# The shift of the exponentials and the queries' high part: two short ScalarE jobs put at the head of a step

## The diff under test

The shift moves from VectorE's list to ScalarE's: `shift_range` becomes an activation (Identity, with a tile `ln_range` as bias, filled once by GpSimd). In a step ScalarE's list was exp 0, exp 1, split 0, split 1, queries' high part, exp 2, exp 3. It becomes shift 0, queries' high part, exp 0, exp 1, split 0, shift 2, split 1, exp 2, exp 3. `neg_max` and `p_bias` lose their padding to two columns.

```diff
+            pool.memset(ln_range[:, :], LN_RANGE16).then_inc(s_pool, 1)
...
-                act.activation(prob[:, t, :], sc[:, t, :], ACT.Exp, bias=p_bias[:, t, 0:1],
+                act.activation(prob[:, t, :], sc[:, t, :], ACT.Exp, bias=p_bias[:, t:t + 1],
                                scale=-1.0, accum_out=p_sum[:, i % 2, t:t + 1]).then_inc(s_exp, 1)
+
+            def shift_range(i, t):
+
+                act.wait_ge(s_masked, i * TILES + t + 2)
+                if i:
+                    act.wait_ge(s_exp, (i - 1) * TILES + t + 2)
+                act.activation(p_bias[:, t:t + 2], neg_max[:, t:t + 2], ACT.Identity, bias=ln_range[:, 0:1])\
+                    .then_inc(s_bias, 1)
...
             for i in range(1, STEPS):
+                shift_range(i, 0)
+                if 2 <= i <= STEPS - B + 1:
+                    q_high(i + 2, (i - 2) % B)
                 exp(i, 0)
                 exp(i, 1)
                 split_high(i, 0)
+                shift_range(i, 2)
                 split_high(i, 1)
-                if 2 <= i <= STEPS - B + 1:
-                    q_high(i + 2, (i - 2) % B)
                 exp(i, 2)
                 exp(i, 3)
...
-            def shift_range(i, t):
-
-                dve.wait_ge(s_masked, i * TILES + t + 2)
-                if i:
-                    dve.wait_ge(s_exp, (i - 1) * TILES + t + 2)
-                dve.tensor_scalar(p_bias[:, t:t + 2, 0], neg_max[:, t:t + 2, 0], LN_RANGE16, None, ALU.add)\
-                   .then_inc(s_bias, 1)
...
                 mask_scores(i, 0)
                 mask_scores(i, 1)
-                shift_range(i, 0)
                 mask_scores(i, 2)
                 mask_scores(i, 3)
-                shift_range(i, 2)
                 invert(i - 1)
                 if 2 <= i <= STEPS - B + 1:
                     q_low(i + 2, (i - 2) % B)
```

More of the change, by code:

```diff
@@ L78, in xattn_moe @@
         base = (nc.sbuf_base + 31) // 32 * 32
-        (ident, one16, ident16, zeros16, cols, stats, mv, rs, shift, tmp, pick16, ones, range_v, neg_max, p_bias, p_sum, p_rinv,
+        (ident, one16, ident16, zeros16, cols, stats, mv, rs, shift, tmp, pick16, ones, range_v, neg_max, p_bias, ln_range, p_sum, p_rinv,
          ), top = lay(base, [
@@ L85, in xattn_moe @@
             ("pick16", [P, E], F16), ("ones", [P, P], F32), ("range_v", [P, 8], F32),
-            ("neg_max", [P, TILES, 2], F32), ("p_bias", [P, TILES, 2], F32), ("p_sum", [P, 2, TILES], F32),
+            ("neg_max", [P, TILES], F32), ("p_bias", [P, TILES], F32), ("ln_range", [P, 1], F32), ("p_sum", [P, 2, TILES], F32),
             ("p_rinv", [P, 2, TILES], F32),
@@ L111, in xattn_moe @@
         (squares,), _ = lay(v_base, [("squares", [P, INNER], F32)])
+        print("slack", nc.sbuf_top - 2 * E * FF * 4 - raw_base)
         assert raw_base <= nc.sbuf_top - 2 * E * FF * 4
@@ L517, in evac_tokens @@
                                    scale=cols[:, 2 * part:2 * part + 1]).then_inc(s_kvT, 1)
-            act.wait_ge(s_pool, 9)
+            act.wait_ge(s_pool, 10)
             act.activation(tmp[:, 1, 0:1], ident[:, 0:1], ACT.Sqrt).then_inc(s_table, 1)
@@ L579, in _ @@
                     split_high(0, n)
+                elif what == "b":
+                    shift_range(0, n)
                 elif what == "x":
@@ L706, in three @@
                 return pe.matmul(o, a_lo, b_hi, start=False, stop=stop, skip_group_check=skip)
-            pe.wait_ge(s_pool, 9)
+            pe.wait_ge(s_pool, 10)
             for g, (w, loaded) in enumerate(((wkv_s, s_wk), (wkv_s, s_wk), (wq_s, s_wq), (wq_s, s_wq))):
@@ L1147, in mask_scores @@
                                                 mask_add[:, i % B, :], -SCALE, -LEAST, ALU.add, ALU.min,
-                                                neg_max[:, t, 0:1]).then_inc(s_masked, 1)
-            def shift_range(i, t):
-                dve.wait_ge(s_masked, i * TILES + t + 2)
-                if i:
-                    dve.wait_ge(s_exp, (i - 1) * TILES + t + 2)
-                dve.tensor_scalar(p_bias[:, t:t + 2, 0], neg_max[:, t:t + 2, 0], LN_RANGE16, None, ALU.add)\
-                   .then_inc(s_bias, 1)
+                                                neg_max[:, t:t + 1]).then_inc(s_masked, 1)
             def invert(i):
@@ L1205, in _ @@
                     mask_scores(0, n)
-                elif what == "b":
-                    shift_range(0, n)
             turned = [[ps[:, bank, j * P:(j + 1) * P] for j in range(4)] for bank in (Q_BANK, INV_BANK)]
```

## What the kernel has to compute

```python
xn = layer_norm(x, g_x, b_x)            # the context
ln = layer_norm(latents, g_l, b_l)      # the tokens
q = einsum('bnd,de->bne', ln, Wq)
kv = einsum('bnd,de->bne', concatenate([xn, ln], axis=1), Wkv)
k, v = split(kv, 2, axis=-1)            # q, k, v are then split into 16 heads
sim = einsum('bhid,bhjd->bhij', q * scale, k)
sim = where(full_mask, sim, max_neg)
attn = softmax(sim, axis=-1)
out = einsum('bhij,bhjd->bhid', attn, v)
out = layer_norm(out.reshape(b, m, INNER) @ Wout, g_o, b_o)
x = x + out
x = x + ffn(layernorm(x))               # 64 experts, 8 a token, and a shared one
```

## The kernel as it stood

| what | value |
|---|---|
| time, median of 3 runs | 454.85 us (454.28 to 456.02) |
| the profiled execution's own time | 453.71 us |
| its span in the trace | 451.7 us |
| PE busy | 363.7 us (81%) |
| DVE busy | 302.0 us (67%) |
| ACT busy | 263.8 us (58%) |
| POOL busy | 269.5 us (60%) |
| DMA queue q1 | 40.78 MB, 50.2% of 16 engines |

### Its profile

One profiled execution on the slowest core, in us unless ns is written; L12 is line 12 of the kernel. 1 busy time (PEld: TensorE's weight loads), 2 busy tenths in 40 slices (PEclk: granted clock), 3 DMA queues, 4 the chain that ended last, 5 costly groups with the idle time before them and its releaser, 6 DMA issues. The chain is left out here.

```text
span 451.7 us, 7499 instructions
## 1 busy us (share of the span) xinstructions
PE 363.7 (81%) x2225; PEld 271.6 (60%) x2225; DVE 302.0 (67%) x732; ACT 263.8 (58%) x507; POOL 269.5 (60%) x346
## 2 busy tenths in 40 slices
PE   3669785978788786978888787867259999999996
PEld 2547464756566565756566565655147677777774
DVE  2888774656666575666667566750877777778885
ACT  3767866474646556474555647570158666666681
POOL 3231228668686867768576776872411677777781
PEclk9699998899999999899989999995558999999999
DMA  7200137787978979889969779788000000000001
GB/s 234 58 1 1 23 70 136 155 131 140 187 133 143 170 142 140 163 139 179 141 124 186 124 143 179 142 158 193 0 0 1 1 1 0 0 0 0 0 1 46
DMA packets 154913, 42.76 MB, mean 95 GB/s; under 512 B 144768, under 2 KB 154496, under 8 KB 154880
## 3 DMA queue, kind: packets, MB, share of 16 engines
q1 hardware_dynamic: 154448, 40.78, 50.2%
q10 hardware_dynamic: 432, 1.57, 1.0%
HBM read 8.26 MB, written 0.52 MB: 19 GB/s over the span
## 5 line engine op out<-in xcount | busy, mean ns | idle before, releaser
L394 POOL TENSOR_TENSOR p<-prob,p 128x512 f16<-128x512 f32 x128 | 146.0, 1161 | 89.5 <-ACT p L557 89.5
L549 ACT ACTIVATE prob<-sc,p_bias 128x512 f32<-128x512 f32 x128 | 91.0, 713 | 101.1 <-DVE p_bias L1155 101.1
L1146 DVE CUSTOM_DVE_ANT_0 sc<-ps,mask_add 128x512 f32<-128x512 f32 x128 | 85.8, 686 | 37.2 <-PE ps L706 36.8
L802 PE MATMUL ps<-pT,v 128*64 128x256 f16 x768 | 49.9, 282 | 5.2 <-DMA pT<-p 5.2
L704 PE MATMUL ps<-kv_hi,q_hi 128*128 128x512 f32 x128 | 52.9, 413 | 1.6 <-DVE q_lo L1180 1.6
L1180 DVE TENSOR_TENSOR q_lo<-ps,q_hi 128x512 fp32r<-128x512 f32 x32 | 22.0, 689 | 45.0 <-ACT q_hi L562 45.0
L705 PE MATMUL ps<-kv_lo,q_hi 128*128 128x512 f32 x128 | 52.0, 406 | 0.0
L706 PE MATMUL ps<-kv_hi,q_lo 128*128 128x512 f32 x128 | 51.8, 405 | 0.0
L1338 DVE TENSOR_TENSOR h<-h,ps 128x1024 f32<-128x1024 f32 (+1 forms) x32 | 39.1, 1221 | 19.0 <-PE ps L928 17.7
L704 PE MATMUL ps<-kv_hi,w_all 128*128 128x512 f32 x32 | 15.7, 492 | 42.9 <-DVE q_lo L1180 42.9
L802 PEld LDWEIGHTS ps<-pT,v 128*64 128x64 f16 x768 | 44.1, 114 | 5.9 <-issue 5.8
(11 more groups left out here) (193 smaller groups left out, 757.6 us busy)
## 6 DMA issues: line engine op xcount, KB each, us to landing
pT<-p SPq DMA_TRANSPOSE x128, 3.3
wup_s<-in_L_ffn_W_up SPq DMA_DIRECT2D x8, 256.0 KB, 3.5
wdn_s<-in_L_ffn_W_down SPq DMA_DIRECT2D x8, 256.0 KB, 3.7
wkv_s<-in_L_xattn_Wkv ACTq DMA_DIRECT2D x2, 512.0 KB, 7.1
x_in<-in_x SPq DMA_DIRECT2D x2, 256.0 KB, 8.0
wq_s<-in_L_xattn_Wq ACTq DMA_DIRECT2D x1, 512.0 KB, 7.6
tok<-in_ctx SPq DMA_DIRECT2D x4, 128.0 KB, 8.1
wo_s<-in_L_xattn_Wout SPq DMA_DIRECT2D x1, 512.0 KB, 5.4
```

Of the source, the lines that this page charges most:

```text
L394: pool.tensor_tensor(p16[:, t, 1, :], prob[:, t, :], p16[:, t, 0, :], ALU.subtract).then_inc(s_plo, 1)
L549: act.activation(prob[:, t, :], sc[:, t, :], ACT.Exp, bias=p_bias[:, t, 0:1], scale=-1.0, accum_out=p_sum[:, i % 2, t:t + 1]).then_inc(s_e ...
L802: mm = pe.matmul(ps[cut, AV_BANK, 0:S], v16[:, b * KT + j, v, pair * P + head * DH:pair * P + (head + 1) * DH], pT[:, i % 2, head, p * KT ...
L1146: return dve.tensor_tensor_reduce(sc[:, t, :], ps[:, SCORE_BANK + (i * TILES + t) % SCORE_BANKS, :], mask_add[:, i % B, :], -SCALE, -LEAST ...
```

## Expected

A loop through all engines was taken to bind the 7.81 us step; cutting it leaves 6.6 us, saving 1.2 in each of 28 steps: 454.85 - 33.6 is about 421 us, range 411 to 437.

## Timing with the edit

The kernel now needs 5.0% less time.

The changed kernel took 432.73 us (median of 4, 430.14 to 433.25) against 454.56 us (453.87 to 456.02) for the kernel before beside it: ratio 0.950, 95% interval 0.946 to 0.955. That is 21.8 us less, where 33.6 were forecast. The profiled run has a span of 431.2 us against 451.7.

The account below looks back on a forecast made before the run.

Parts of the forecast that it names:

- That the wait goes: Before the queries' matmuls on TensorE: VectorE ends the low part near 169.4, so the 1.60 us wait a step goes.
- That the exponentials come no later: On ScalarE: shift about 0.19 us and high part 0.57, with hand-over little over the 0.68 of VectorE's shift.
- The term that was mis-sized: Attention step after the change: 6.6 us, 1.2 saved in each of 28 steps that make queries, 33.6 us.
- TensorE's own floor: Attention step: without the wait before the queries, TensorE sets 6.2 us a step.
- the DMA share of 0.72: Transposes in the attention step: 5.6 us of DMA, with the experts' weights on top every fourth step.
- The upper end of the range: Attention steps: DMA holds a step at 7.2 us; the range ends at 437 us.
- The way to slower: ScalarE: Identity and Exp share no table, four loads of 1.28 us a step, about 523 us; slower by over 0.5%: 0.04.

## Looking back

### Why the prediction was right, and where it was off

**Main cause.** In the attention steps that make queries, the matmuls for the next quarter of them waited some 1.6 us for the low part of the one before, 42.9 us in all, because ScalarE took its high part only behind two exponentials and two splits of the same step. This is the group of the first of these matmuls before, and after:

```profile
L704 PE MATMUL ps<-kv_hi,w_all 128*128 128x512 f32 x32 | 15.7, 492 | 42.9 <-DVE q_lo L1180 42.9
```

```profile
L718 PE MATMUL ps<-kv_hi,w_all 128*128 128x512 f32 x32 | 17.6, 549 | 0.4 <-DVE q_lo L1186 0.4
```

With this high part alone moved to the head of ScalarE's step the kernel took 428.9 us against 454.1 (ratio 0.943), as much as the whole change brings (432.7 us; 430.5 when measured again). A step fell from 7.91 to 7.09 us on average in the changed kernel.

**That the wait goes.** The prediction said that VectorE would end the low part while TensorE is still busy with the product with the values. It did: in the step shown the low part ended at 165.05, the queries' matmuls began at 166.18 without a wait, and of the 42.9 us that TensorE waited for the low part 0.4 is left.

**That the exponentials come no later.** The prediction put the shift and the high part ahead of them at little over the time of VectorE's shift. From the second maximum to the first exponential it took 0.72 us after (163.02 to 163.74), 0.75 before (167.08 to 167.83). The shift on ScalarE was put at 0.19 us by a row of another instruction and measured 0.28 to 0.30; from its start to the first exponential it is 0.68 us (163.06 to 163.74), high part included, as long as VectorE's shift took. The conclusion stands, though the row it rested on was another instruction's.

**What the shift is worth.** The prediction gave it no term of its own. Moved alone, it brought 3.2 us (450.9 against 454.1 us, ratio 0.992), since it was one link of the loop that bound. Moved with the high part it brought nothing that can be measured: without it the kernel was at 428.9 us, with it at 432.7 and 430.5. Once the loop is cut, the exponentials' start is not what the step waits for; exchanging shift and high part ahead of them made no measurable difference either (431.6 against 430.5 us).

**The term that was mis-sized.** The prediction took 6.6 us for a step after the change and 1.2 us saved in each, 33.6 us in all. It measured 7.09 us and 0.82 saved (against a mean of 7.91; the prediction's 7.81 was one step), 22 us. TensorE's own floor was about right (6.2 by the prediction; 5.98 and 6.11 in steps without any wait). What stood above the floor was thought to be bytes, the DMA share of 0.72 plus the experts' weights. About half of it was the round of a buffer that the prediction didn't add up: the float16 halves of the probabilities have one buffer for each tile, and the fourth tile's round through it is high part (0.57 us), low parts of the third and fourth tile (2.27), and 3.65 from the end of the low part until the transpose has landed and the buffer is free: 6.49 us. In a step of 7.81 us this round had over a microsecond to spare, so that the trace of before hardly showed it (5.6 us of waits for it in the whole span, by ScalarE and GpSimd). In the changed kernel it was never shorter than 6.45 us, and at times took up to 8.4. With a second buffer for three of the four tiles a step fell to 6.54 us and the kernel to 417.3 us, 13 to 15 us less than the changed kernel, at the same bytes; only with this further change does the time come near the 421 us of the prediction. What ScalarE still waits for there is the landing of the tile that kept its one buffer (20.8 us in 100 to 240 us). With the weights' loads taken out of the steps, a step fell to 6.77, so the loads account for 0.2 to 0.3 us. The rest stays open: where it was looked at, with those loads gone, a step of 7.13 us had two transposes that landed 4.63 and 3.97 us after their issue instead of 3.29, and why they landed late isn't known. The upper end of the range, a step of 7.2 us held by DMA, was the better guess in size; that more bytes moved once the second buffer was there (185 GB/s against 166) speaks against full rings as its reason.

**The way to slower.** The fear was a load of ScalarE's function tables at each change between Identity and Exp. The trace after has one load of 1283 ns at the attention's exponentials, as before. The Trainium skill, ScalarE: Activation LUTs, section on table sets, says that cheap functions such as copy and identity are in every set as filler; by that rule no load comes, and the trace agrees.

### What to carry to other kernels

When an engine waits in every step for a short job on another engine, look at what stands ahead of that job in program order: here the job's input had been ready for over 5 us (the queries' matmuls end at 164.8, the high part began at 170.3), and moving it up was worth 5 to 6% without taking any work away. Before sizing such a gain, add up every round through a single buffer (write, transfer, landing, next write), also those that show nearly no wait at the present length of a step; the longest of them can be the next floor rather than the busiest engine, as here with 6.49 us against TensorE's 6.1. Of two moves made together one can be the whole gain: the shift's move was worth 3.2 us alone and nothing measurable beside the other, so try the parts apart.

### What the runs showed of the hardware

VectorE's shift of two columns took 0.17 us at times and 0.68 at others. In the kernel before, the long ones end with GpSimd's running instruction, 0.02 to 0.03 us after it. These are rows of the two engines' timelines:

```profile
165.47 2.29 POOL L394 TENSOR_TENSOR p<-prob,p 128x512 f16<-128x512 f32 x2
...
173.28 2.29 POOL L394 TENSOR_TENSOR p<-prob,p 128x512 f16<-128x512 f32 x2
```

```profile
169.04 0.17 DVE L1155 TENSOR_SCALAR p_bias<-neg_max 128x2 f32<-128x2 f32 x1
174.96 0.64 DVE L1155 TENSOR_SCALAR p_bias<-neg_max 128x2 f32<-128x2 f32 x1
```

GpSimd's two ended at 167.76 and 175.57; the shifts that began at 167.11 (0.68 us) and 174.96 ended at 167.79 and 175.60, 0.03 us later each time. At 169.04 GpSimd was idle, and the shift took 0.17. Over the whole kernel the instruction ranged from 161 to 1187 ns. The same work on ScalarE took 278 to 297 ns, longer than VectorE's best and steady. That VectorE waits behind GpSimd is what the Trainium skill, SBUF — State Buffer, section on SBUF's two separate sides, describes: a pair of ports that GpSimd, and VectorE in some of its instructions, lock for the whole instruction, and that ScalarE doesn't use; the trace agrees. The maskings, which read PSUM, kept their 0.69 us beside the same GpSimd work.

A transpose of a tile (262 KB, 128 x 1024 float16) landed 3.3 us after its issue in the median, before as after, 5.4 us at most, although the DMA share in 100 to 150 us rose from 0.87 to 0.96. The Trainium skill, DMA: Bandwidth & Descriptors, section on the anatomy of one DMA, puts some 2 us of fixed cost in a transfer, for the GpSimd-issued kind, while SyncE issues these; no run here splits the 3.3 us into its parts.

Issuing a transpose also keeps SyncE busy, as its group after shows (ns, min/median/max):

```profile
L318 SPq DMA_TRANSPOSE pT<-p x128: 1231/1336/2630, 54.5 to 287.1; - x128
```

The median of 1.34 us is more than the 1.135 us in which GpSimd ends a low part. Behind four low parts in a row the transposes so fall back: with the weights' loads taken out of the steps, the fourth of a row was issued at 247.71, where its low part ended at 247.03, and this 0.7 us lies within the round of that tile's buffer.
